# An adaLN layer with causal attention and eight routed experts: nine places of its order changed

**Profile.** One profiled execution on the slowest core, in us unless ns is written; L12 is line 12 of the kernel. 1 busy time (PEld: TensorE's weight loads), 2 busy tenths in 40 slices (PEclk: granted clock), 3 DMA queues, 4 the chain that ended last, 5 costly groups with the idle time before them and its releaser, 6 DMA issues.

```text
span 1432.2 us, 25394 instructions; the slowest of 8 cores (1410.3 to 1432.2 us)
## 1 busy us (share of the span) xinstructions
PE 1332.7 (93%) x8936; PEld 773.1 (54%) x8936; DVE 578.9 (40%) x958; ACT 521.3 (36%) x763; POOL 391.0 (27%) x548
## 2 busy tenths in 40 slices
PE   4699988999999889799799999999999999999998
PEld 3344554555555444345366566576576476454853
DVE  5673656666544586122132232232232232232223
ACT  2677887888888455102011011011011011010210
POOL 2573222222312354602122131121121221232121
PEclk9999999999999999899899999999999999999999
DMA  9996886988764998686989988997999989989793
GB/s 282 245 137 121 163 152 139 183 176 163 124 100 92 195 308 291 160 155 117 195 145 186 185 172 159 199 188 134 203 184 156 200 179 150 200 298 157 150 209 124
DMA packets 90521, 253.28 MB, mean 177 GB/s; under 512 B 34576, under 2 KB 34592, under 8 KB 89632
## 3 DMA queue, kind: packets, MB, share of 16 engines
q0 software_dynamic: 41552, 159.45, 62.3%
q1 hardware_dynamic: 46544, 88.02, 21.7%
q10 hardware_dynamic: 2304, 4.20, 0.8%
HBM read 340.47 MB, written 58.78 MB: 279 GB/s over the span
## 4 chain that ended last, share of the span: by engine, by line
PE 76%; DMA 11%; issue 5%; ACT 4%; DVE 2%; POOL 1%; another core or an unknown queue 1%; SPq 0%; ACTq 0%; DVEq 0%; POOLq 0%
PE S L821 36%; PE z L866 9%; PE ut L866 9%; PE ut L706 7%; PE ut L602 6%; PE S L622 4%; DMA xw<-x 3%; PE S L681 3%; ACT PT L1032 2%; DMA y<-XR,il_s 1%; PE z L681 1%; DMA wf<-wmod 1%; DMA wm<-wmod 1%; DMA ring<-wrt 1%; ACT rec L1021 1%
## 5 line engine op out<-in xcount | busy, mean ns | idle before, releaser
L1066 ACT ACTIVATE sil<-S 128x384 f32<-128x384 f32 (+2 forms) x240 | 109.4, 456 | 686.4 <-PE S L821 660.5
L821 PE MATMUL S<-XgT,ring 128*128 128x384 bf16 x2048 | 334.3, 326 | 4.4 <-ACT XgT L1086 2.3
L1313 DVE TENSOR_TENSOR act<-sil,S 128x384 bf16<-128x384 f32 (+2 forms) x240 | 122.2, 510 | 425.7 <-PE S L821 401.2
L821 PEld LDWEIGHTS S<-XgT,ring 128*128 128x128 bf16 x2048 | 200.2, 98 | 136.5 <-issue 4.9
L821 PE MATMUL S<-Hb,shw 128*128 128x256 bf16 (+1 forms) x1792 | 230.3, 291 | 10.9 <-DVE act L1313 10.8
L821 PEld LDWEIGHTS S<-Hb,shw 128*128 128x128 bf16 x1792 | 175.3, 98 | 63.9 <-issue 18.9
L350 POOL DMA_DIRECT2D ring<-wrt x160 | 85.6, 539 | 379.2 <-PE S L821 335.5
L1032 ACT ACTIVATE PT<-S 128x1024 bf16<-128x1024 f32 x168 | 168.2, 1023 | 32.6 <-PE S L681 24.6
L706 PE MATMUL ut<-PT,Vb 128*128 128x256 bf16 (+1 forms) x1152 | 158.7, 268 | 11.6 <-DVE st L1194 7.3
L706 PEld LDWEIGHTS ut<-PT,Vb 128*128 128x128 bf16 x1152 | 100.9, 98 | 78.7 <-issue 51.0
L602 PE MATMUL ut<-Hb,wqk 128*128 128x512 bf16 x512 | 131.4, 381 | 1.1
(11 more groups left out here) (118 smaller groups left out, 1274.8 us busy)
## 6 DMA issues: line engine op xcount, KB each, us to landing
ring<-wrt POOLq DMA_DIRECT2D x160, 512.0 KB, 12.7
wm<-wmod SPq DMA_DIRECT2D x32, 512.0 KB, 10.4
wbf<-wrt POOLq DMA_DIRECT2D x32, 512.0 KB, 8.1
ring<-wbf POOLq DMA_DIRECT2D x32, 512.0 KB, 5.3
wf<-wmod SPq DMA_DIRECT2D x16, 512.0 KB, 11.1
xt<-x SPq DMA_DIRECT2D x16, 512.0 KB, 7.8
wsb<-wsh POOLq DMA_DIRECT2D x16, 512.0 KB, 10.3
xw<-x SPq DMA_DIRECT2D x16, 512.0 KB, 5.9
```

Source lines behind the costliest of these rows:

```text
L821: mm = e.matmul(out, w[:, m * 1024 + dc * 128: m * 1024 + (dc + 1) * 128], rhs, start=(dc == 0), stop=(dc == DC - 1), skip_group_check=True)
L1066: e.activation(sil[q % 2][:, 0:n], S2[q % 2][:, 0:n], AF.Silu).then_inc(a_sl, 1)
L1313: e.tensor_mul(act[:, o:o + n], sil[q % 2][:, 0:n], S2[q % 2][:, 512:512 + n]).then_inc(v_act, 1)
```

**Timings so far.**

| | us |
|---|---|
| median of 3 runs | 1440.3 (1438.51 to 1451.11) |
| the profiled execution | 1433.78 |
| its span on the slowest core (core 3) | 1432.2 |
| spans of the other cores | 1410.3 to 1431.7 |
| TensorE (PE) busy | 1332.7 (93%) |
| VectorE, ScalarE, GpSimd busy | 578.9, 521.3, 391.0 |

**Task.**

```python
mod = silu(c) @ wmod                       # sa, ca, ga, sb, cb, gb, 1024 wide each
h = layernorm(x) * (1 + ca) + sa           # x: 2048 x 1024 per core
q, k, v = 16 heads of 64 from h; softmax(causal(q k^T) / 8) v
x = x + ga * (W_O @ z)
h = layernorm(x) * (1 + cb) + sb
shared = (silu(h @ sh_gate) * (h @ sh_up)) @ sh_down        # inner width 2048
top_id, score = argmax(h @ gate_w), sigmoid(max(h @ gate_w))
routed = expert[top_id](h * score)         # 8 experts of the same form
x = x + gb * (shared + routed)
```

**Modification.** Nine places are retimed or reordered; the arithmetic of every output stays, and four more units of weights (20 to 23 of expert 0) are read as bf16 copies, 52 copied units instead of 48. The wqk load of a round stands at its start instead of at step 22 of the round before it. The first four shared-unit loads stand inside the norm, at tiles 4, 6, 8 and 10. Groups 0 to 4 of slice 0 are put between the last tiles of the norm. The down pass of the shared unit's fourth tile comes after the turns of expert 0's rows. The transposes of the rows of experts 2 to 7 wait for the first down pass ahead of them. The sum of expert 0's third tile is put in later, inside the next slice's products.

```diff
-COPIED = [(_e, _r) for _e, _a, _b in [(6, 0, 24), (7, 16, 24)]
+COPIED = [(_e, _r) for _e, _a, _b in [(0, 20, 24), (6, 0, 24), (7, 16, 24)]
...
-CAST_N = (7, 8, 9, 10, 11, 12, 13, 14)
-CAST_AT = [(_f, _p) for _f, _ps in enumerate((
-    (5, 12, 18, 24, 31),
...
+CAST_N = (6, 7, 8, 9, 10, 11, 12, 13, 14)
+CAST_AT = [(_f, _p) for _f in range(FC)
+           for _p in ((6, 14, 22, 30) if _f < 5 else
+                      (3, 8, 13, 18, 23, 28, 33) if _f == 5 else
+                      (2, 6, 10, 14, 18, 22, 26, 30))]
...
-NEARLY = 4
+NEARLY = 5
...
                     e.wait_ge(p_up, GU0["e", ex - 1] + IC)
+                    if ex > 1:
+                        e.wait_ge(p_j, GROUP_FIRST["s" if ex - 1 in SLICED
+                                                   and ex < E8 else "e",
+                                                   ex - 1] + 1)
...
-                for t in range(NB + 4):
+                for t in range(NB + 3):
                     if t < NB:
                         project_o(t)
-                    if 3 <= t < NB + 3:
+                    else:
+                        gate_up("s", 0, t - NB)
+                    if t >= 3:
                         turn_h2(t - 3)
                     if t >= 4:
                         logits(t - 4)
-                    if t >= NB:
-                        gate_up("s", 0, t - NB)
+                gate_up("s", 0, 3)
+                logits(NB - 1)
+                gate_up("s", 0, 4)
                 ranks()
                 for ic in range(NEARLY, IC):
                     gate_up("s", 0, ic)
-                for b in range(4):
+                for b in range(3):
                     down("s", 0, b)
                 for sc in range(NSC):
                     turn_row(sc)
+                down("s", 0, 3)
...
                 for t in range(NB + 3):
+                    if t >= NB:
+                        silus("s", 0, [t - NB])
                     if t >= 3:
                         keep_h2T(t - 3)
-                    if t >= NB:
-                        silus("s", 0, [t - NB])
...
+                silus("s", 0, [NEARLY - 2])
...
-                        products("s", ex)
+                        products("s", ex, range(0, 6))
+                        if ex == 1:
+                            put_y("e", 0, NSC - 1)
+                        products("s", ex, range(6, IC))
...
-                        if job[1] == ex and JOB[job] < LAST:
+                        if ex == 0 and job == ("e", 0, NSC - 1):
+                            take_y(*job)
+                        elif job[1] == ex and JOB[job] < LAST:
                             add_y(*job)
...
-                    if i % NPAIR == 22:
-                        e.wait_ge(p_u, 8 * (fc + 1))
-                        if fc + 2 < FC:
-                            load_qk(fc + 2)
-                        if fc == 7:
-                            load_sh(e, 4)
-                            load_sh(e, 5)
+                    if i % NPAIR == 0 and 1 <= fc < FC - 1:
+                        e.wait_ge(p_u, 8 * fc)
+                        load_qk(fc + 1)
+                    if i == (FC - 1) * NPAIR + 22:
+                        e.wait_ge(p_u, 8 * FC)
+                        load_sh(e, 4)
+                        load_sh(e, 5)
...
-                for u in range(4):
-                    load_sh(e, u)
...
+                    if t in (4, 6, 8, 10):
+                        load_sh(e, t // 2 - 2)
```

**Predicted.** TensorE, busy 93% of the span, was taken to bound the kernel. Terms of 4 + 4 + 2 + 6 + 2 + 1.5, about 19.5 us, took 1440.3 us to 1421 us, with a range of 1408 to 1436 us.

**Outcome.** Change in run time: -0.83%.

Over 20 runs of each, the changed kernel took 1437.67 us (median; 1427.51 to 1596.26) and the kernel before 1445.35 us (1438.51 to 1539.27). The ratio of the two is 0.9917, with a 95% interval of 0.9891 to 0.9943: faster by 0.8%, 12 us of 1445. The profiled execution took 1432.67 us, its span on the slowest core (core 0) is 1431.0 us.

What follows compares the result with a forecast made beforehand.

Steps and rivals of the forecast that it cites:

- one wait of 6.85 us for a tile of x: Second norm: with four shared-unit loads started inside it, TensorE's wait behind a store and reload shrinks; 3 to 5 us off.
- strongest way to a slower kernel: Heavier late casts and loads inside the norm delay x tiles by 2 us every second round, the stall grows: 1446 us.
- the move of the wqk loads: Wqk loads: TensorE waits for none of them, so nothing was put down for moving them.
- The shared unit's first group, put in the gap after the last projection: After the last projection: group 0 fills TensorE's 3.26 us wait for the turned tile and its cold restart; 4 us off.
- The turns of expert 0's rows ahead of the shared unit's fourth down pass: After three turns of rows: the fourth down pass covers the 2.29 us wait for their copy; 2 us off.
- Four bf16 units for expert 0: Expert 0's first down pass: the last four late weight units, half the bytes in bf16, come sooner; 6 us off.
- The later transposes of gathered rows: Expert 6: its 2.36 us wait for a unit goes, as turned rows move one pass later; 2 us off.
- The sum of expert 0's third tile moved to a later place: The moved sum takes 1 to 2 us more off, counted as 1.5 us.
- The stall in slice 0: Stall of 10.55 us at 598.50 us: its cause is not touched by the change, so it was left as it is.

**Why the prediction was wrong.**

The forecast was 1421 us, 19.5 us less than the 1440.3 us of before, with a range of 1408 to 1436. The kernel took 1437.67 us, and the ratio of 0.9917 is a gain of 12 us of 1445. The direction was right and the size was not: 12 us came of 19.5. On the forecast's own base of 1440.3 us the ratio gives 1428 us. What lies beyond that is no step of the forecast: the base over twenty runs is 1445.35 us, and the median of the changed kernel lies above base times ratio.

**The main cause: the second norm lost 13.7 us where 4 us were to be gained.** From the first to the last W_O group TensorE took 83.0 us and not 69.3; of the 13.7 us, 5.5 only use up an attention that ended sooner, and the last W_O group started 8.2 us later than before. The forecast took one wait of 6.85 us for a tile of x as something that would shrink once four shared-unit loads stood inside the norm and not ahead of it. That much happened: with the old casts and these loads inside the norm, the first store of y took 3.1 us, and 10.4 us with the loads ahead of it. What the forecast had wrong is the price: for the loads at later tiles it only left part of that wait in, and for the casts (the copies of weights from fp32 to bf16 in HBM) its sum has no term. The change also puts eight casts and not five in each of the last two rounds of attention, seven in the one before, and the last of them landed 7 to 16 us after the norm's first store of y was issued, on every core; in the kernel before the last cast landed 2 to 5 us ahead of it. The issues from 430 to 500 us say so directly. Those of the slowest core before (KB each, median us to landing):

```profile
wbf<-wrt POOLq DMA_DIRECT2D x5, 512.0 KB, 6.5
```

and of the slowest core of the changed kernel:

```profile
wbf<-wrt POOLq DMA_DIRECT2D x7, 512.0 KB, 17.6
```

From 430 to 475 us the DMA engines of these two cores were busy for 0.63 of the time and for all of it. Put alone into the kernel before, the new casts made first to last W_O group 76.5 us long and not 69.0 (on the six cores at full granted clock in attention), and the whole kernel was no faster (0.9998). Taken out of the changed kernel, they gave back 7.6 us of that stretch (83.0 to 75.4) and the last W_O group started 10.6 us sooner. The rest belongs to the four loads inside the norm, but not as a sum: they cost 7 us when the old casts leave room (75.4 against 68.4 us, one profile of each, on different chips), and nothing when the new ones do not (83.0 us inside, 82.6 us ahead). The forecast named heavier casts and loads in the norm as its strongest way to a slower kernel; that mechanism was the real one, but no term of the sum held it. The Trainium skill says in "DMA: Bandwidth & Descriptors", section "Queues, rings and completion order", that each DMA engine goes round-robin between the queues for which it has work, a packet at a time. The traces agree with that as far as they go: the stores of y come from another queue than the casts, and with the casts alone changed the first of them took 18.5 us against 10.1, on the mean of the same six cores.

**The forecast put the move of the wqk loads (the weights of the q and k projections) at nothing, as TensorE waits for none of them.** This step failed as well, to the other side. The wait was one step removed: a load of modulation weights took 19.13 us beside a wqk load and a cast, VectorE waited for it, and TensorE waited 6 us for VectorE early in the third round of attention. The wqk loads moved alone brought the end of attention from 474.3 to 467.1 us and the kernel to 0.9959 of before (0.992 to 0.9999). The wqk loads were not the whole cause: the new casts alone, four and not five in that round and the one before, freed five of the eight cores of the wait. The chain of waits before the change had shown it. Much of this gain did not reach the end of the norm once the new casts were in: with them, attention ending at 470.7 or at 468.8 us led to a last W_O group at 549.2 or 551.8 us.

**The shared unit's first group, put in the gap after the last projection, 4 us: right.** From the last W_O group to the ranks (the matmuls that number each expert's tokens) the changed kernel took 24.8 us with one more group of 3.5 us, against 25.3: 4.0 us for the same work. The other kernels with the new order took 24.9 to 25.5 us there, so 3.3 us or more each.

**The turns of expert 0's rows ahead of the shared unit's fourth down pass, 2 us: right.** The wait of 2.29 us for their copy is gone, and the stretch fell from 31.4 us to 28.9 us on cores at full granted clock, and to 29.8 on the mean.

**Four bf16 units for expert 0, 6 us: right in kind, a little large.** Its first down pass fell from 20.0 to 15.4 us, and by 6 us in two other comparisons (20.1 to 13.8 with the new casts alone, 21.2 against 15.4 with the old casts put back). Two waits for fp32 units are left ahead of them, of 2.89 and 3.13 us on the slowest core, and these are longer than the 1.56 and 2.23 us of before.

**The later transposes of gathered rows, 2 us: right.** The wait for a unit of weights in expert 6's first down pass was 0.64 to 4.70 us on all eight cores before, 2.8 us on the mean. In the five kernels with the later transposes it is gone on 38 of 40 cores, and 0.22 and 0.48 us on the other two.

**The sum of expert 0's third tile moved to a later place, 1 to 2 us: not seen.** No run moved it alone. The other wait of size behind expert 0's first down pass, that of expert 1's groups for VectorE's products, did not shrink: 2.5 us on the mean of the cores before and 3.4 us after. From that pass to expert 7's slice, four variants of the changed kernel took 603.1 to 604.6 us, and the three kernels with the old order 606.1 to 607.7 us, which the transposes nearly account for. In the changed kernel's own profile a granted clock of 0.97 to 0.98 on four cores hid it, with 607.4 us.

**The stall in slice 0 (the shared unit's first 512 tokens), left alone: right.** VectorE's products made TensorE wait 4.3 us there on the mean of the cores before and 5.2 after. In both profiles it fell on cores 0 to 3 alone, 6 to 13 us on each, and in all eight profiles on the cores of one half of the chip alone, in seven of them the half that held the slowest core. The trace names no cause for it beyond "another core or an unknown queue", and it was not tried.

Added up by stretches the changed kernel gains 5 to 6 us (5.5 + 4.0 + 2.5 + 0.6 + 4.6 + 3.4, less 13.7 and 1.4), with the cores at full granted clock and the variants taken for the long stretch. The timed ratio says 12, and it is that of the slowest core. In 13 timed runs of the kernel before, beside the experiments, the mean of the eight cores was 1425.7 us and the slowest core 14.7 us above it; its profile has nearly that mean, 1424.8 us, but a slowest core only 7.4 us above. In 12 of the changed kernel the mean was 1423.5 us and the slowest core 8.2 us above it. So on the mean of the cores the timed gain is about 2 us, and most of the rest is a slowest core nearer to the others. Why it is nearer stays open.

**What to carry to other kernels.**

Before a transfer is moved, add up what all queues must move by the time that the next stretch begins: a stretch bound by stores and reloads pays for copies that were issued before it began and are still under way. A gain ahead of such a stretch need not be a gain at the end, and where two changes fill the same DMA time, one of them taken out may seem to cost nothing, as the four loads did here. Look at the mean of the cores beside the slowest one, as a change can move the two by different amounts. A transfer for which TensorE never waits can still hold it up through another engine, so follow each longer wait back through the chain to the DMA, and look at what was issued beside it.

**What the runs showed that was not expected.**

- Copies from HBM to HBM on GpSimd's queue slow stores from SyncE's queue: with the new list of copies alone (eight and not five in each of the last two rounds), the norm's first store took 18.5 us and not 10.1. With five a round and the four shared-unit loads inside the norm it took 3.1 us, against 10.4 us with them ahead.
- Seven casts in each of the third and fourth rounds of attention and six in the fifth, where the changed kernel has four, put the end of attention off by 16 us, from 468.8 to 485.1 us. Every core had a wait of 6.5 to 15.3 us near the end of the fourth round; on the core with 7.5 us it led back to a load of modulation weights that took 32 us. At four in those rounds there was none.
- Several W_O groups that followed a wait of only 1 to 3 us took 5.30 us for the sixteen matmuls that otherwise take 3.61, so a short wait in the norm can cost 1.7 us beyond its own length. One group that followed a wait of 3.28 us did not, so the wait alone does not decide it.
